# Batch 0's skip terms on GpSimd: moved from behind the third group's weighted inputs to between two powers in the front

## The edit

Both GpSimd instructions of `skip_terms(0)`, with their waits, go from behind `build_w(2)` and `rms_of_delta(1)` to between the second and the third power of the front. Batch 1's skip terms stay.

```diff
-            for step, b in ((rstd_of_h0, 0), (rstd_of_features, 1), (rstd_of_h0, 1)):
+            for step, b in ((rstd_of_h0, 0), (rstd_of_features, 1), (skip_terms, 0), (rstd_of_h0, 1)):
                 step(b)
...
                 if group == 0:
                     rms_of_delta(1)
-                    skip_terms(0)
```

## What the kernel has to compute

```python
h = token_features_layernorm_mlp(x, itok)             # per token, 192 channels
u = layernorm(h)
# selective scan over 512 tokens, 16 states for each of 192 channels
bc = u @ W_bc;  B_sel, C_sel = bc[..., :16], bc[..., 16:]
delta = clamp(rms(softplus(u @ W_dt @ W_dtp + b_dt)) * rms_scale)
...                                                   # A_bar, Bx from delta, B_sel and neighbours of u
h_t = A_bar * h_(t-1) + Bx                            # associative_scan
y = sum_n C_sel[n] * h_t[n]
h = h + y + D_param * u                               # the skip terms are D_param * u + h
h = h + quantized_ffn(layernorm(h))                   # 192 -> 768 -> 192
```

## Where the time went without the edit

| | |
|---|---|
| median of 3 runs | 177.86 us |
| the profiled execution | 176.56 us, span 174.7 us on the slowest core |
| spans of the 8 cores | 170.2 to 174.7 us |
| busy: PE, DVE, ACT, POOL | 84%, 82%, 63%, 60% |
| DMA, share of 16 engines by fortieths of the span | no more than 0 tenths from the seventh slice (26 us) until the output |
| GpSimd, idle before the third power (43.25 us) | 10.34 us, ended by the DVE's statistics |
| GpSimd, `build_w(3)` | 67.02 to 70.08 us |
| TensorE, first use of `build_w(3)` | in the 16 matmuls of L1405 that begin at 73.80 us |
| waits from 60 to 105 us that GpSimd ended for another engine | none among the rows of the view |
| the chain, by line | POOL skip L544 4%, POOL w L353 3%, POOL w L357 2%; L500 and L503 do not appear |

### One profiled run, no edit

The page is one execution under the profiler, slowest core; times in us unless marked ns, Lnnn a source line. Parts: engine busy times, 40 slices in busy tenths (PEclk is TensorE's granted clock), DMA queues, the critical chain, the costliest instruction groups (busy, mean ns, idle before and its releaser), DMA issues.

```text
span 174.7 us, 2928 instructions; the slowest of 8 cores (170.2 to 174.7 us)
## 1 busy us (share of the span) xinstructions
PE 147.5 (84%) x1013; PEld 117.1 (67%) x1013; DVE 142.4 (82%) x329; ACT 109.6 (63%) x222; POOL 104.9 (60%) x107
## 2 busy tenths in 40 slices
PE   7849889599899958899999996798999867698991
PEld 3517757438649948788898985776777767584471
DVE  6532839996987597899999999969969977996594
ACT  2101432139788899984988544897989988035870
POOL 6882002400103979999599997599999957642000
PEclk9996999789999978999999999999999999999969
DMA  2544850000000000000000000000000000100102
GB/s 50 98 43 135 210 112 0 0 0 0 0 6 0 0 0 4 4 0 0 0 0 4 0 0 4 0 0 2 6 0 0 0 0 4 45 0 0 49 0 90
DMA packets 5538, 3.78 MB, mean 22 GB/s; under 512 B 2402, under 2 KB 4948, under 8 KB 5524
## 3 DMA queue, kind: packets, MB, share of 16 engines
q1 hardware_dynamic: 4980, 3.56, 8.1%
q0 software_dynamic: 256, 0.03, 0.9%
q10 hardware_dynamic: 288, 0.01, 0.1%
HBM read 2.81 MB, written 0.79 MB: 21 GB/s over the span
## 4 chain that ended last, share of the span: by engine, by line
PE 31%; DVE 27%; ACT 24%; POOL 8%; issue 7%; DVEq 0%; ACTq 0%; POOLq 0%
DVE e L1136 8%; PE banks L1405 6%; ACT prod L767 4%; PE banks L1429 4%; DVE acc L1156 4%; ACT abar L757 4%; PE banks L1257 4%; POOL skip L544 4%; PE banks L1276 3%; POOL w L353 3%; DVE stat L899 2%; POOL w L357 2%; ACT L620 1%; PE banks L1331 1%; DVE up L1235 1%
## 5 line engine op out<-in xcount | busy, mean ns | idle before, releaser
L1136 DVE TENSOR_TENSOR_SCAN e<-banks,abar 128x512 f32<-128x512 f32 x48 | 55.6, 1204 | 2.6 <-ACT abar L757 2.6
L1405 PE MATMUL banks<-bidiag,w 128*128 128x129 f32 (+1 forms) x384 | 50.0, 281 | 6.3 <-DVE e L1136 6.2
L1405 PEld LDWEIGHTS banks<-bidiag,w 128*128 128x128 f32 x384 | 46.0, 193 | 8.9 <-DVE e L1136 5.6
L353 POOL TENSOR_TENSOR w<-s,bc 128x512 f32<-128x512 f32 x30 | 30.7, 1042 | 10.8 <-ACT bc L667 10.7
L1429 PE MATMUL banks<-ident,e 128*128 128x128 f32 x192 | 26.5, 285 | 4.7 <-DVE e L1136 2.8
L757 ACT ACTIVATE abar<-xT_lo,abias_lo 128x512 f32<-128x512 f32 x32 | 22.6, 730 | 11.6 <-DVE e L1136 11.5
L1156 DVE SCALAR_TENSOR_TENSOR acc<-banks,bc,acc 128x192 f32<-128x192 f32 x72 | 25.0, 408 | 3.6 <-PE banks L1429 3.6
L1429 PEld LDWEIGHTS banks<-ident,e 128*128 128x128 f32 x192 | 22.0, 146 | 8.2 <-DVE acc L1156 3.7
L544 POOL TENSOR_TENSOR skip<-skip,prod 128x768 f32<-128x768 f32 x12 | 21.8, 1816 | 5.0 <-ACT prod L767 4.5
L483 POOL TENSOR_SCALAR rstd<-mv 128x4 f32<-128x4 f32 x4 | 0.8, 194 | 28.5 <-DVE mv L903 18.1
L357 POOL TENSOR_TENSOR w<-s,bc 128x512 f32<-128x512 f32 x15 | 16.8, 1119 | 0.0
(11 more groups left out here) (223 smaller groups left out, 248.5 us busy)
## 6 DMA issues: line engine op xcount, KB each, us to landing
out_h<-xn SPq DMA_DIRECT2D x4, 192.0 KB, 2.0
w2raw<-in_ffn_w2T SPq DMA_DIRECT2D x1, 576.0 KB, 7.8
vid_b<-in_var_ids SPq DMA_DIRECT2D x2, 256.0 KB
wraw_lo<-in_ffn_w1T SPq DMA_DIRECT2D x1, 384.0 KB, 4.0
aa_row<-in_alpha_a SPq DMA_DIRECT2D x1, 384.0 KB, 6.2
wraw_hi<-in_ffn_w1T SPq DMA_DIRECT2D x1, 192.0 KB, 4.7
feat<-in_tok_table,tok_sb POOLq DMA_INDIRECT x8
aw_row<-in_alpha_w SPq DMA_DIRECT2D x1, 96.0 KB
```

What stands on the lines that cost most here:

```text
L353: first = eng.tensor_tensor(w[:, slot, js, 0:2, :], s[b][:, js, 0:P].unsqueeze(2).broadcast_to([P, JB // 2, 2, P]), of_states[:, js].broad ...
L1136: nc.vector.tensor_tensor_scan(e[:, tile % ER, :], v_ps[:, tile % VR, :], abar[:, tile % AR, :], 0.0, ALU.add, ALU.mult).then_inc(scan_don ...
L1405: last = nc.tensor.matmul(v_ps[:, tile % VR, j * P:j * P + cols], w[:, group % WR, j, r, :], bidiag[:, 0:cols], start=(j == 0), stop=(j == ...
```

## Timing with the edit

Run time went up by 5.6%.

Ten runs of the changed kernel have a median of 184.50 us (183.61 to 186.24), ten of the kernel before 177.47 us (174.27 to 179.60). The medians are 7.0 us (4.0%) apart, and no run of the one kernel reaches the times of the other. Taken over the fast runs of each kernel alone, those near its own fastest with no die held up at a lower clock than the other, the ratio is 1.056, with a 95% interval of 1.044 to 1.069. The kernel is slower, and its time lies outside the range of 177.2 to 178.4 us.

A forecast was written before the change was run, and what follows sets the result against it. Where the skip terms stood, the DVE's scans were taken to pace the kernel, with ScalarE and TensorE in step. The sum was 177.86 - 0 + 0, about 177.8 us, range 177.2 to 178.4.

The forecast's parts named there:

- a gain of 0 where the skip terms stood: GpSimd's later queue: work up to 3.7 us earlier still meets waits for ScalarE until 83.02 and 86.64 us; gain 0.
- a cost of 0 where they went: Front, between GpSimd's second and third power: terms fit its idle time and the DVE loses nothing; cost 0.
- GpSimd's idle stretch in the front: 10.34 us idle, ending at 43.25 us; terms were to run from 32.9 to about 36.7 us, by 39 us if stretched.
- The DVE was to lose nothing beside them: DVE beside the moved terms: xn took 1.25 us with GpSimd at work and without, so loss 0.
- The way to a slower kernel: Long GpSimd instructions slow the DVE between 33 and 37 us, including xT_hi's copy: 1.3 us, about 178.6 us; slower, chance 0.18.

## Afterwards

### Why the prediction was wrong

The prediction was 177.8 us, from a gain of 0 where the skip terms stood and a cost of 0 where they went; measured were 184.50 us. The main cause: in the front, GpSimd's two skip instructions ran at the same time as four small DVE instructions that normalize batch 1's features, and these waited for GpSimd. On a core that both kernels reach level, they took 3.72 us instead of 0.93 us. TensorE, which turns these features ahead of batch 0's projection, stood still for 3.18 us instead of 0.39 us, its clock fell from 2.4 to 1.2 GHz, and on some of the cores, the ones that set the time, it stayed there for 17 us or more. With 2.67 us of other DVE work put at this place and GpSimd left alone, the kernel took 183.92 us, against 184.50 us with the change and 177.5 us before.

- The terms' leaving GpSimd's later queue was to gain nothing. Right. All 3.7 us became idle time before the scaled input, which waits for ScalarE (0.22 us before, 3.90 us after on the same core).
- The terms were to fit into GpSimd's idle stretch in the front. Right. They ran at once and took 3.9 us; the third of GpSimd's powers of the front, which comes after them, waited for the DVE and not for them.
- The DVE was to lose nothing beside them, so that the new place cost 0. This is the step that failed: the DVE lost 2.8 us. The 0 was drawn from one pair of rows: the normalization of x (xn) took 1.25 us with GpSimd at work and 1.25 us without. But GpSimd's instruction beside it was a power over 4 elements a partition, and it was that one which was stretched, from 1.05 to 1.64 us. The row told that the two engines get in each other's way and not which one must wait. With an instruction of 768 elements already running on GpSimd, the DVE's waited for its end: on another core two of the four took 1.58 and 1.78 us and ended 0.04 us behind GpSimd's instructions of 2.02 and 1.83 us, where one takes 0.30 us alone. With one of GpSimd's two instructions in the front the four took 2.23 us, and with both held back until the DVE had made the feed-forward's scales, which moved them from 30 to 39 us, 0.93 us. The Trainium skill, page "SBUF — State Buffer", section "Who interferes with whom", says that the DVE and GpSimd share a pair of SBUF ports, that whichever starts first has it for its whole instruction and the other blocks fully, and that `tensor_scalar` is among the DVE operations that can take it. The trace agrees: the DVE's `tensor_scalar` instructions that started second waited to within 0.04 us of GpSimd's end.
- If the DVE did lose time, it was to be 1.3 us, about 178.6 us in all, at the copy of half of batch 0's turned x (xT_hi). The way to a slower kernel was named, but put at the wrong instruction and mis-sized twice. The copy ended at 35.01 us, and of TensorE's matmuls only those of L1333 take it, which begin near 36.9 us; those of L1331 at 35.50 us take ScalarE's copy of the other half. The instructions with hardly any room were the four that normalize batch 1's features: they end at 33.95 us, and TensorE turns the features (L1301) at 34.06 us. The kernel before on its slowest core, a row of the DVE's timeline and three of the chain that ended last:

```profile
33.02 0.93 DVE L972 TENSOR_SCALAR xhat<-feat,mv,rstd 128x37 f32<-128x37 f32 x4
```

```profile
34.06 1.01 PE banks L1301 x4
...
35.50 1.39 PE banks L1331 x2
36.89 1.03 PE banks L1333 x2
```

- As to its size, the stall was 2.8 us, of the 3.9 us that GpSimd's two instructions took. And the clock wasn't in the sum: with 16 clock-keeping matmuls in the hole, and the stall as it was, the kernel took 180.88 us, so some 3.6 us of the loss or more were TensorE at half clock. On one core that stood level with the kernel before until 30 us, the delay was 2.79 us out of the hole and 9.29 us at the next turned x. The Trainium skill, page "TensorE: Matmul & The Clock Gate", section "What's actually happening", describes a gate that activity opens; the trace agrees as far as the granted clock went from 1.00 to 0.50 in the hole on that core, and read 1.00 on it from 28 to 58 us when the hole was filled.
- The time of an execution is that of its slowest of eight cores. 55 of 104 core spans had a low mean clock (0.935 or less), and each of the 13 recorded executions had at least two such cores, so the median shows close to the full price of the long stretch, not half of it. In the profiled execution the two slowest cores had also lost time at half clock ahead of 18 us, before the moved instructions ran; how much of the 184.50 us such early stretches make is open.

With the terms kept in the front but held back in this way, the kernel took 179.37 us and not 177.5 us. GpSimd's sum then met the DVE's weighting of softplus (1.84 us for 0.96 us), which the rows show and no run takes away. No place in the front was shown to be free.

What stays open is why the half-clock stretch is 7 us on some cores and 17 to 20 us on others around the same hole. When the clock fell doesn't settle it: on cores 0 and 4 of the profiled execution it had fallen before the new hole began, and the stretches were 6.8 and 20.5 us.

### What to carry to other kernels

An idle stretch of GpSimd isn't free when the DVE is busy in it: look at which DVE instructions stand beside it, and reckon that each long GpSimd instruction put there may hold up the DVE until it ends, above all ahead of a short DVE step that TensorE waits for. A row in which a short GpSimd instruction does the DVE no harm says nothing of a long one. Where a kernel fills TensorE's waits to keep its clock, as this one does, a new hole has two prices, its length and what the clock loses behind it, and the slowest of the cores pays both.

### What was not expected of the hardware

- Small instructions suffer most in proportion: a DVE instruction of 37 elements a partition went from 0.30 to 1.78 us, while one of 768 elements (0.56 us) that had started ahead of GpSimd's lost nothing, and GpSimd's first term took 2.04 us beside it in place of 1.85 us.
- With the change, every stretch of 2 us from 36 to 50 us on core 1 had TensorE busy for all of it, and yet the clock came back only at about 50 us; on core 0 of the same execution it was back at 38 us.
- With the product alone in the front the new hole was only 1.38 us, and two of eight cores still had a stretch of half clock of 17.1 us, where no core had more than 3.4 us there in the profiled execution of the kernel before.
